# Attention in rounds: queries of three rounds projected earlier, heads scaled and values mixed a step later

## The chip, the cores and the metric

One Trainium2 chip, 8 cores. Each core computes one sequence of the batch of 8 by itself; no core talks to another. The metric is the device time of the slowest core in microseconds.

## The reference

Per core: one sequence x of 512 tokens by 128, fp32. An attention layer with one shared key/value head, then a mixture-of-experts layer, each behind a layer norm and added to x.

```python
q = x @ Wq; kv = x @ Wkv; k, v = jnp.split(kv, 2, axis=-1)      # 16 query heads of 64, one k, one v
q, k = apply_rope(pos, q), apply_rope(pos, k)
sim = einsum('bhid,bjd->bhij', q * scale, k)                    # causal mask, row maximum subtracted
out = einsum('bhij,bjd->bhid', softmax(sim), v) @ Wo
x = x + out; x = x + experts(layernorm(x))                      # top 2 of 8, LoRA on shared weights
```

## The kernel before

The attention part runs in 8 rounds. Rounds 0 to 3 serve the first 256 query tokens ("short": 128 or 256 keys under the causal mask), rounds 4 to 7 the last 256 ("long": 384 or 512 keys). A round serves four heads and has 4 steps; step n is round r = n // 4, place s = n % 4: 128 query tokens (l = s // 2) of two heads (p = s % 2). `step_of` (L63) gives these. The order of every engine is written out by hand in a loop over the 32 steps, one loop for VectorE (L710), one for ScalarE (L933), one for TensorE (L1238); the engines meet through semaphores. An instruction that waits holds up all that is behind it on its engine.

A step on its way: TensorE makes the scores (`score`, L1048 and L1050, keys split into a high and a low part); VectorE takes negated row maxima and writes the masked scores (`row_max`, L534); ScalarE takes exponents and row sums (`exponents`, L856); TensorE transposes the probabilities two steps later (`turn_probs(n - 2)`, L1062), ScalarE copies them out (`copy_turned`, L865), TensorE multiplies with the values one round later (`mix_values(r - 1, p)`, L1078, one call per half of the heads), into PSUM bank 7.

A round's queries on their way, all through PSUM bank 6 and one set of buffers: TensorE `project_queries` (L999), VectorE `scale_queries` (two multiplies by the cosine and sine tables, L474, L475), GpSimd `rotate` (two adds, L314, L315), TensorE `transpose_queries` (L1030), ScalarE `high_queries` (two copies, L840, L841), VectorE `split_queries` (two subtracts, L492, L494), which raises `q_ready`. All of a round's scores wait for it.

A round's softmax divisors: VectorE `row_reciprocal` (L544) each step, then `flip_inverse` (L550) at the start of the next round; the SP queue stores the 32-row result to DRAM (L270), waits, and reads it back spread over the partitions (L275, `inv_wide`); VectorE `scale_heads` (L566) multiplies the mixed values with it, TensorE `project_heads` (L1088) applies the output weights into bank 7, VectorE `add_to_x` (L555) adds that to x and frees bank 7: `mix_values(r - 1, 0)` waits for `x_added`.

```python
if s == 0 and r >= 2:                    # VectorE, L712
    scale_heads(r - 2)
row_max(n)
```

So in round r VectorE scales the heads of round r - 2, whose divisors were flipped in round r - 1. Score buffers: three in short rounds (score n waits for the row maxima of step n - 3), two in long ones. After the rounds comes the expert part, which the change does not touch.

## Time and profile before

| what | us |
|---|---|
| median of 3 runs | 140.2 (139.78 to 140.51) |
| the profiled execution's own time | 139.45 |
| its span, slowest core (5; core 7 equal) | 137.4 |
| spans of cores 0 to 7 | 135.4, 137.1, 135.3, 136.7, 136.8, 137.4, 137.0, 137.4 |
| PE / DVE / ACT / POOL busy, core 5 | 122.9 / 95.9 / 88.2 / 38.0 |

A span reaches from the first to the last instruction of a core; 2.05 us of the profiled execution's time lie around the longest. Busy times are averages over parts with different limits, and a busy TensorE is not one at its peak.

### The profile page before, as it was taken

To read this page: it belongs to the slowest core of one execution; us is meant where nothing else is said; L and a number is where in the kernel's file an instruction comes from. 1 tells how busy PE (TensorE), PEld (TensorE's weight loads), DVE (VectorE), ACT (ScalarE), POOL (GpSimd) and SP (SyncE) were. 2 spreads that over 40 slices of the span, in tenths; PEclk is the share of its full clock that TensorE was granted. 3 is DMA by queue.
4 is the path that set the end of the run, shared out by engine and by line. 5 is a ranking of instruction groups with operands and counts; after the bars stand their busy time and mean duration, and the time that the engine had idled before them with its cause. 6 is when DMAs were issued, how large, how long until landed. Compare 5 with 4: busy or idle time off the path is not lost.

```text
span 137.4 us, 2802 instructions; the slowest of 8 cores (135.3 to 137.4 us)
## 1 busy us (share of the span) xinstructions
PE 122.9 (89%) x896; PEld 104.6 (76%) x896; DVE 95.9 (70%) x357; ACT 88.2 (64%) x240; POOL 38.0 (28%) x64
## 2 busy tenths in 40 slices
PE   5855766996979979999999999999999999999991
PEld 5744755695776957896798788779799998999880
DVE  0778799576796796969896668865246997369423
ACT  3215998876868789999769789689514761088010
POOL 5117903206035072072219900000632000720000
PEclk9999999999999999999999999999999999999999
DMA  4799500200202002002002000200200000000101
GB/s 90 189 260 266 200 0 6 71 8 8 69 1 78 3 4 76 5 1 76 2 1 65 19 0 1 79 5 1 67 9 5 0 0 0 0 0 5 38 2 41
DMA packets 9343, 6.02 MB, mean 44 GB/s; under 512 B 1264, under 2 KB 8432, under 8 KB 9328
## 3 DMA queue, kind: packets, MB, share of 16 engines
q1 hardware_dynamic: 8768, 5.45, 14.1%
q10 hardware_dynamic: 560, 0.39, 1.2%
q8 instruction: 7, 0.11, 0.3%
q14 instruction: 8, 0.07, 0.2%
HBM read 5.54 MB, written 0.29 MB: 42 GB/s over the span
## 4 chain that ended last, share of the span: by engine, by line
PE 58%; DMA 13%; ACT 8%; DVE 8%; issue 5%; SPq 4%; POOL 1%; DVEq 0%; ACTq 0%; POOLq 0%
PE psum L1078 11%; PE psum L1062 9%; DMA inv_wide<-inverses 8%; PE psum L1119 7%; PE psum L1120 7%; PE psum L1121 7%; PE psum L1048 5%; ACT probs L856 4%; PE psum L1050 4%; DMA inverses<-inv_turned 3%; PE psum L1088 3%; SPq L270 2%; DMA x<-in_x 2%; DVE probs L534 2%; ACT probs_T L865 2%
## 5 line engine op out<-in xcount | busy, mean ns | idle before, releaser
L856 ACT ACTIVATE probs<-probs,neg_max 128x128 f32<-128x128 f32 (+3 forms) x64 | 35.2, 556 | 7.7 <-DVE neg_max L534 7.5
L534 DVE CUSTOM_DVE_ANT_0 probs<-psum,mask 128x128 f32<-128x128 f32 (+3 forms) x64 | 28.7, 486 | 8.0 <-PE psum L1050 7.8
L1048 PE MATMUL psum<-k_hi,q_split 128*128 128x256 f32 (+2 forms) x64 | 22.8, 368 | 2.7 <-DVE q_split L485 1.4
L865 ACT ACTIVATE probs_T<-psum 128x256 f32<-128x256 f32 (+3 forms) x32 | 22.2, 694 | 4.2 <-PE psum L1062 4.0
L1062 PE MATMUL psum<-ident,probs 128*128 128x128 f32 x160 | 22.8, 273 | 0.4 <-ACT probs_T L865 0.3
L1078 PE MATMUL psum<-probs_T,v 128*64 128x256 f32 (+1 forms) x192 | 20.6, 352 | 0.0
L1062 PEld LDWEIGHTS psum<-ident,probs 128*128 128x128 f32 x160 | 18.6, 141 | 2.3 <-issue 1.1
L1050 PE MATMUL psum<-k_lo,q_split 128*128 128x256 f32 (+2 forms) x64 | 19.9, 323 | 0.0
L1078 PEld LDWEIGHTS psum<-probs_T,v 128*64 128x64 f32 x192 | 12.4, 136 | 7.1 <-issue 2.0
L1048 PEld LDWEIGHTS psum<-k_hi,q_split 128*128 128x128 f32 x64 | 12.0, 188 | 5.5 <-issue 3.7
L314 POOL TENSOR_TENSOR q_rot<-q_cos,q_sin 128x256 f32<-128x256 f32 x6 | 4.4, 730 | 36.3 <-DVE q_sin L475 36.3
L1050 PEld LDWEIGHTS psum<-k_lo,q_split 128*128 128x128 f32 x64 | 12.1, 189 | 0.4
L856 ACT ACTIVATION_READ_ACCUMULATOR probs<-probs,neg_max 128x1 f32 x64 | 12.3, 191 | 0.0
L379 POOL TENSOR_TENSOR zm_hi<-mask_T,z_hi 128x256 fp32r<-128x256 f32 x4 | 2.9, 733 | 30.8 <-DVE zm_lo L653 30.8
L566 DVE TENSOR_TENSOR heads_T<-psum,inv_wide 128x512 f32<-128x512 f32 x8 | 5.5, 691 | 7.5 <-DMA inv_wide<-inverses 5.9
L902 ACT ACTIVATE gated<-psum 128x256 f32<-128x256 f32 x16 | 6.0, 385 | 7.0 <-PE psum L1121 6.7
L1030 PE MATMUL psum<-ident,q_rot 128*128 128x128 f32 x32 | 5.1, 283 | 4.8 <-POOL q_rot L315 4.3
L661 DVE TENSOR_TENSOR hidden<-gated,psum 128x256 f32<-128x256 f32 x16 | 6.6, 418 | 3.2 <-ACT gated L902 3.2
L1030 PEld LDWEIGHTS psum<-ident,q_rot 128*128 128x128 f32 x32 | 3.5, 140 | 6.6 <-POOL q_rot L315 5.7
L1088 PE MATMUL psum<-wo,heads_T 128*128 128x128 f32 x64 | 8.4, 274 | 0.0
L999 PE MATMUL psum<-wq,xnT 128*128 128x256 f32 x32 | 8.2, 379 | 0.0
L1088 PEld LDWEIGHTS psum<-wo,heads_T 128*128 128x128 f32 x64 | 8.0, 191 | 0.0
(166 smaller groups left out, 265.8 us busy)
## 6 DMA issues: line engine op xcount, KB each, us to landing
inv_wide<-inverses SPq DMA_DIRECT2D x16, 128.0 KB, 3.1
wo<-in_wo SPq DMA_DIRECT2D x1, 512.0 KB, 9.2
inverses<-inv_turned SPq DMA_DIRECT2D x32, 1.0 KB
wq<-in_wq SPq DMA_DIRECT2D x1, 256.0 KB, 6.4
w_gate<-in_w_gate SPq DMA_DIRECT2D x1, 256.0 KB, 8.3
w_up<-in_w_up SPq DMA_DIRECT2D x1, 256.0 KB, 7.2
b_gate<-in_b_gate SPq DMA_DIRECT2D x1, 256.0 KB, 7.4
b_up<-in_b_up SPq DMA_DIRECT2D x1, 256.0 KB, 6.9
```

The costliest lines, as they stand in the source:

```text
L534: nc.vector.tensor_tensor_reduce(out=probs[s][:, h, 0:(i + 1) * P], in0=scores(n)[:, h, 0:(i + 1) * P], in1=mask[:, S - (i + 1) * P:], sca ...
L856: nc.scalar.activation(at, at, ACT.Exp, bias=neg_max[:, s, h:h + 1], scale=-1.0, accum_out=row_sum[:, s, h:h + 1]).then_inc(exp_done, 1)
L865: nc.scalar.activation(probs_T[r % 2][:, 2 * p:2 * p + 2, 0:i + 1, l * P:(l + 1) * P], turned(m).rearrange("p h (j q) -> p h j q", q=P), A ...
L1030: last = nc.tensor.transpose(out, q_rot[:, 2 * s:2 * s + 2, :].rearrange("p h d -> p (h d)"), ident[:, :])
L1048: nc.tensor.matmul(out, q, k_hi[:, 0:seen_keys(i)], start=h == 0 or not together, stop=False, skip_group_check=True)
L1050: last = nc.tensor.matmul(out, q, k_lo[:, 0:seen_keys(i)], start=False, stop=h == 1 or not together, skip_group_check=True)
L1062: last = nc.tensor.transpose(turned(m)[:, h, j * P:(j + 1) * P], probs[s][:, h, j * P:(j + 1) * P], ident[:, :])
L1078: last = nc.tensor.matmul(mixed[h * DH:(h + 1) * DH, p * HS + lo:(p + 1) * HS], v[:, j, :], probs_T[r % 2][:, 2 * p + h, j, lo:HS], start= ...
L1088: last = nc.tensor.matmul(mixed[:, l * P:(l + 1) * P], heads_T[:, (p * HT + l) * P:(p * HT + l + 1) * P], wo[:, 2 * (r % COUPLES) + p, :], ...
L1119: nc.tensor.matmul(out, w_hi[n][:, at], hi, start=start, stop=False, **more)
L1120: nc.tensor.matmul(out, w_hi[n][:, at], lo, start=False, stop=False, **more)
L1121: return nc.tensor.matmul(out, w_lo[n][:, at], hi, start=False, stop=stop, **more)
```

## The change

It concerns rounds 2, 3 and 4 (the third to the fifth). `project_queries` and `scale_queries` of these move from place 0 of the round before to place 3 of the round before that; their `transpose_queries`, `high_queries` and `split_queries` move from place 2 of the round before to place 1. A projection now also waits until bank 6 is free (`q_ready`, r + 3). In rounds 2, 3 and 4 `scale_heads` moves from place 0, ahead of the row maxima, to place 1, behind them; `project_heads` and `add_to_x` from place 1 to 2; and `mix_values(r - 1, 0)` from place 2 to 3. No instruction is added or removed.

```diff
--- before.py
+++ after.py
@@ -65,6 +65,16 @@
     r, s = divmod(n, ROUND_STEPS)
     l, p = divmod(s, 2)
     return r, s, l, p, HT * (r // COUPLES) + l
+
+
+def early(r):
+
+    return 2 <= r <= COUPLES
+
+
+def heads_step(r):
+
+    return 2 if early(r) else 1
 
 
 def seen_keys(i):
@@ -709,19 +719,25 @@
             split_first_queries(1)
             for n in range(STEPS):
                 r, s, l, p, i = step_of(n)
-                if s == 0 and r >= 2:
+                if s == 0 and r > COUPLES:
                     scale_heads(r - 2)
                 row_max(n)
                 if n > 0:
                     row_reciprocal(n - 1)
                 if s == 0 and r >= 1:
                     flip_inverse(r - 1)
-                if s == 0 and 1 <= r < ROUNDS - 1:
+                if s == 0 and COUPLES < r + 1 < ROUNDS:
                     scale_queries(r + 1)
-                if s == 1 and r >= 2:
+                if s == 1 and early(r):
+                    scale_heads(r - 2)
+                if s == heads_step(r) and r >= 2:
                     add_to_x(r - 2)
-                if s == 2 and 1 <= r < ROUNDS - 1:
+                if s == 1 and early(r + 1):
                     split_queries(r + 1)
+                if s == 2 and COUPLES < r + 1 < ROUNDS:
+                    split_queries(r + 1)
+                if s == 3 and early(r + 2):
+                    scale_queries(r + 2)
                 if n == 0:
                     rotate_first_half(1)
                 if n == 2:
@@ -934,11 +950,13 @@
                 r, s, l, p, i = step_of(n)
                 if n == 3:
                     high_keys(1)
-                if n == 2 or (s == 2 and 1 <= r < ROUNDS - 1):
+                if n == 2 or (s == 2 and COUPLES < r + 1 < ROUNDS):
                     high_queries(r + 1)
                 if s >= 2:
                     copy_turned(n - 2)
                 exponents(n)
+                if s == 1 and early(r + 1):
+                    high_queries(r + 1)
                 if s < 2 and n >= 2:
                     copy_turned(n - 2)
 
@@ -1249,13 +1267,19 @@
                     transpose_queries(1)
                 if n == 3:
                     turn_keys(1)
-                if r == 1 and s == 0:
-                    pe.wait_ge(wq_loaded[2], 16)
-                if s == 0 and 1 <= r < ROUNDS - 1:
+                if s == 3 and early(r + 2):
+                    if r == 0:
+                        pe.wait_ge(wq_loaded[2], 16)
+
+                    pe.wait_ge(q_ready, r + 3)
+                    project_queries(r + 2)
+                if s == 1 and early(r + 1):
+                    transpose_queries(r + 1)
+                if s == 0 and COUPLES < r + 1 < ROUNDS:
                     project_queries(r + 1)
-                if s == 1 and r >= 2:
+                if s == heads_step(r) and r >= 2:
                     project_heads(r - 2)
-                if s == 2 and 1 <= r < ROUNDS - 1:
+                if s == 2 and COUPLES < r + 1 < ROUNDS:
                     transpose_queries(r + 1)
                 if r == COUPLES + 3 and s == 2:
                     rank_inputs(0)
@@ -1266,7 +1290,7 @@
 
                     pe.wait_ge(late_k_copied, 1)
                     pe.wait_ge(v_ready, 2)
-                if s == 2 and r >= 1:
+                if s == (3 if early(r) else 2) and r >= 1:
                     mix_values(r - 1, 0)
                 if s == 3 and r >= 1:
                     mix_values(r - 1, 1)
```

VectorE at the turn to round 2 and through its first three places (steps 8 to 10). L566/L576 scales heads, L550/L560 flips divisors, L474 and L475 (L484, L485) scale queries, L492 and L494 (L502, L504) split them, L555/L565 adds to x. Before:

```order
L566 TENSOR_TENSOR heads_T<-psum,inv_wide 128x512 [waits heads_in_psum,inv_spread0]
L534 ISA probs,neg_max<-psum,mask 128x128 [waits exp_done,probs_turned,scores_ready]
...
L544 RECIPROCAL row_inv<-row_sum 128x2 [waits exp_done]
L550 STREAM_TRANSPOSE inv_turned<-row_inv 128x32 [waits inv_ready]
L474 TENSOR_TENSOR q_cos<-psum,rope 128x512 [waits q_rotated,q_in_psum,rope_scaled]
L475 TENSOR_TENSOR q_sin<-psum,rope 128x512
L534 ISA probs,neg_max<-psum,mask 128x128 [waits exp_done,probs_turned,scores_ready]
...
L544 RECIPROCAL row_inv<-row_sum 128x2 [waits exp_done]
L555 TENSOR_TENSOR x<-psum,x 128x256 [waits wo_done]
L534 ISA probs,neg_max<-psum,mask 128x256 [waits exp_done,probs_turned,scores_ready]
...
L544 RECIPROCAL row_inv<-row_sum 128x2 [waits exp_done]
L492 TENSOR_TENSOR q_split<-psum,q_split 64x512 [waits q_high]
```

and with the change:

```order
L544 ISA probs,neg_max<-psum,mask 128x128 [waits exp_done,probs_turned,scores_ready]
...
L554 RECIPROCAL row_inv<-row_sum 128x2 [waits exp_done]
L560 STREAM_TRANSPOSE inv_turned<-row_inv 128x32 [waits inv_ready]
L544 ISA probs,neg_max<-psum,mask 128x128 [waits exp_done,probs_turned,scores_ready]
...
L554 RECIPROCAL row_inv<-row_sum 128x2 [waits exp_done]
L576 TENSOR_TENSOR heads_T<-psum,inv_wide 128x512 [waits heads_in_psum,inv_spread0]
L502 TENSOR_TENSOR q_split<-psum,q_split 64x512 [waits q_high]
L504 TENSOR_TENSOR q_split<-psum,q_split 64x512 [waits q_high]
L544 ISA probs,neg_max<-psum,mask 128x256 [waits exp_done,probs_turned,scores_ready]
...
L554 RECIPROCAL row_inv<-row_sum 128x2 [waits exp_done]
L565 TENSOR_TENSOR x<-psum,x 128x256 [waits wo_done]
L544 ISA probs,neg_max<-psum,mask 128x256 [waits exp_done,probs_turned,scores_ready]
```

The row maxima and the flip of the divisors now come ahead of the scaling of the heads; the scaling of queries has left this stretch for the end of the round before, and both splits stand ahead of the third place's row maxima.

TensorE in round 3 (from place 1 of it to the turn to round 4). L1088/L1106 projects heads, L1030 (in the change L1048) transposes queries, L1062/L1080 turns probabilities, L1078/L1096 mixes values; scores are L1048 before and L1066 in the change. Before, from step 13:

```order
L1048 MATMUL psum<-k_hi,q_split 128x256 [waits max_ready]
...
L1088 MATMUL psum<-wo,heads_T 128x128 [waits heads_T_ready]
...
L1062 MATMUL psum<-ident,probs 128x128 [waits probs_T_ready,exp_done]
...
L1048 MATMUL psum<-k_hi,q_split 128x256 [waits max_ready]
...
L1030 MATMUL psum<-ident,q_rot 128x128 [waits q_rotated]
...
L1062 MATMUL psum<-ident,probs 128x128 [waits probs_T_ready,exp_done]
...
L1078 MATMUL psum<-probs_T,v 64x256 [waits probs_T_ready,x_added]
...
L1048 MATMUL psum<-k_hi,q_split 128x256 [waits max_ready]
```

and with the change:

```order
L1066 MATMUL psum<-k_hi,q_split 128x256 [waits max_ready]
...
L1048 MATMUL psum<-ident,q_rot 128x128 [waits q_rotated]
...
L1080 MATMUL psum<-ident,probs 128x128 [waits probs_T_ready,exp_done]
...
L1066 MATMUL psum<-k_hi,q_split 128x256 [waits max_ready]
...
L1106 MATMUL psum<-wo,heads_T 128x128 [waits heads_T_ready]
...
L1080 MATMUL psum<-ident,probs 128x128 [waits probs_T_ready,exp_done]
...
L1066 MATMUL psum<-k_hi,q_split 128x256 [waits max_ready]
...
L1080 MATMUL psum<-ident,probs 128x128 [waits probs_T_ready,exp_done]
...
L1096 MATMUL psum<-probs_T,v 64x256 [waits probs_T_ready,x_added]
...
L1096 MATMUL psum<-probs_T,v 64x256 [waits probs_T_ready]
...
L1066 MATMUL psum<-k_hi,q_split 128x384 [waits k_ready,max_ready,q_ready]
```

The transposes of queries and the projection of heads have changed places, and both halves of the mixing stand at the end of the round, behind the last score.

## Rows read from the trace of the kernel before

**Rows 1.** The cores: span from first to last instruction, mean granted TensorE clock.

```profile
core 2: 135.3 us, clock 0.998
...
core 5: 137.4 us, clock 1.000
core 6: 137.0 us, clock 0.988
```

**Rows 2.** Timeline of PE, core 5: start us, us, engine, line, operation, count [idle before <-releaser].

```profile
19.26 0.39 PE L1048 MATMUL psum<-k_hi,q_split 128*128 128x256 f32 x1 [1.24 <-DVE q_split L494]
...
24.16 0.66 PE L1030 MATMUL psum<-ident,q_rot 128*128 128x128 f32 x4 [1.46 <-POOL q_rot L315]
...
28.03 1.02 PE L999 MATMUL psum<-wq,xnT 128*128 128x256 f32 x4
28.89 0.60 PE L1062 MATMUL psum<-ident,probs 128*128 128x128 f32 x4
29.25 0.36 PE L1048 MATMUL psum<-k_hi,q_split 128*128 128x256 f32 x1
...
29.80 1.05 PE L1088 MATMUL psum<-wo,heads_T 128*128 128x128 f32 x8
...
32.85 0.66 PE L1030 MATMUL psum<-ident,q_rot 128*128 128x128 f32 x4 [1.08 <-POOL q_rot L315]
...
41.49 0.66 PE L1030 MATMUL psum<-ident,q_rot 128*128 128x128 f32 x4 [1.04 <-POOL q_rot L315]
...
44.79 0.44 PE L1048 MATMUL psum<-k_hi,q_split 128*128 128x384 f32 x1
...
45.60 1.03 PE L999 MATMUL psum<-wq,xnT 128*128 128x256 f32 x4
...
50.47 0.66 PE L1030 MATMUL psum<-ident,q_rot 128*128 128x128 f32 x4 [0.45 <-POOL q_rot L315]
51.41 0.85 PE L1062 MATMUL psum<-ident,probs 128*128 128x128 f32 x6 [0.29 <-ACT probs_T L865]
...
55.58 0.45 PE L1048 MATMUL psum<-k_hi,q_split 128*128 128x384 f32 x1
```

**Rows 3.** Timeline of PE, core 2, the same columns.

```profile
19.36 0.38 PE L1048 MATMUL psum<-k_hi,q_split 128*128 128x256 f32 x1 [1.24 <-DVE q_split L494]
...
53.45 0.45 PE L1048 MATMUL psum<-k_hi,q_split 128*128 128x384 f32 x1
```

**Rows 4.** Timeline of PE, core 6.

```profile
20.26 0.39 PE L1048 MATMUL psum<-k_hi,q_split 128*128 128x256 f32 x1 [0.61 <-DVE q_split L494]
...
55.12 0.45 PE L1048 MATMUL psum<-k_hi,q_split 128*128 128x384 f32 x1
```

**Rows 5.** Timeline of DVE (VectorE), core 5.

```profile
21.22 0.21 DVE L550 STREAM_TRANSPOSE inv_turned<-row_inv 128x32 f32<-128x32 f32 x1
...
28.69 0.69 DVE L566 TENSOR_TENSOR heads_T<-psum,inv_wide 128x512 f32<-128x512 f32 x1 [0.94 <-DMA inv_wide<-inverses]
...
30.04 0.67 DVE L474 TENSOR_TENSOR q_cos<-psum,rope 128x512 f32<-128x512 f32 x1
...
34.87 0.69 DVE L494 TENSOR_TENSOR q_split<-psum,q_split 64x512 fp32r<-64x512 f32 x1
35.59 0.42 DVE L534 CUSTOM_DVE_ANT_0 probs<-psum,mask 128x256 f32<-128x256 f32 x1
...
36.28 0.16 DVE L544 RECIPROCAL row_inv<-row_sum 128x2 f32<-128x2 f32 x1
```

**Rows 6.** Timeline of ACT (ScalarE), core 5.

```profile
29.68 0.40 ACT L856 ACTIVATE probs<-probs,neg_max 128x128 f32<-128x128 f32 x1 [0.99 <-DVE neg_max L534]
...
30.46 0.58 ACT L865 ACTIVATE probs_T<-psum 128x512 f32<-128x512 f32 x1
...
33.54 0.59 ACT L840 ACTIVATE q_split<-psum 64x512 fp32r<-64x512 f32 x1 [0.58 <-PE psum L1030]
```

**Rows 7.** Timeline of POOL (GpSimd), core 5.

```profile
22.70 0.72 POOL L314 TENSOR_TENSOR q_rot<-q_cos,q_sin 128x256 f32<-128x256 f32 x1 [5.59 <-DVE q_sin L475]
```

## Prediction

> **What bounds the kernel now.** I read four views of the profiled execution, in this order. First the cores [rows 1]: two spans are some 2 us under the longest although all do the same work, so something that differs by core costs time. Then TensorE's timeline on core 5, the slowest [rows 2]: in the short rounds it is busy except for a stop in each round at the transposes of queries (idle 1.46, 1.08, 1.04 and, in round 4, 0.45 us, each released by GpSimd's rotation), and one of 0.29 us behind ScalarE. Then VectorE's timeline [rows 5] for what holds the rotation back: `scale_heads` at the head of the round sits idle 0.94 us until the divisors are back from DRAM, 28.69 against the flip at 21.22, a trip of 7.5 us; the scaling of queries stands behind it. Last, the same stretch on two other cores [rows 3, 4].
>
> The stretch that the change can alter begins where TensorE has been waiting for round 1's queries (step 4, call it A) and ends at the first scores of round 5 (step 20, call it B). Core 5 takes 55.58 - 19.26 = 36.3 us from A to B, core 2 53.45 - 19.36 = 34.1, core 6 55.12 - 20.26 = 34.9 [rows 2 to 4]. From B to the end of the span it is 137.4 - 55.6 = 81.8 on core 5, 81.9 on both others [rows 1 to 4]: behind B the cores are alike, so B decides the time. It also shows two reasons to be late at B: a late A (core 6, a full 1.0 us) and waits for divisors (core 5, 2.2 us more than core 2).
>
> **TensorE's own work between A and B.** A stop is 0.16 us longer from issue to issue than shown, since matmuls overlap: the projection shows 1.02 but the next operation starts 0.86 later [rows 2]. Five stops are so 4.32 + 5 x 0.16 = 5.1 us, and the work is 36.3 - 5.1 = 31.2. The change moves two transposes of probabilities (step 1's) from before A to behind it, since the new projection ahead of them waits for A: four take 29.25 - 28.89 = 0.36, so 0.3. Work now: 31.5. All else is a new set of stops. For these I follow the chains by the durations in the rows, on core 5's clock.
>
> **Stop 1, transposes in round 1.** Projection 0.86, turning 0.3, scores 0.55, turning 0.36, scores 0.55 [rows 2] bring TensorE from 19.26 to 21.9. The queries are in PSUM at 20.3; two multiplies of 0.67 that overlap a little, 1.2 in all [rows 5], two GpSimd adds of 0.72 [rows 7] and 0.15 of handing over end at 23.1. Stop 1.2, before 1.6.
>
> **Stop 2, the same in round 2.** The late turning of step 1 holds ScalarE: its exponents of step 3 start at 20.8, those of step 4 (two of 0.40, [rows 6]), a copy (0.58) and those of step 5 fill it to 24.25. Only then come the two high copies, 0.6 each [rows 6]; the second split (0.69, [rows 5]) ends at 26.25. Both splits now stand ahead of step 6's row maxima on VectorE. Two pairs of row maxima (36.28 - 35.59 = 0.69 each, [rows 5]) with their reciprocals bring VectorE to 27.9, scaling to 29.2, the rotation to 30.7. TensorE is there at 29.8. Stop 0.95, before 1.2.
>
> **Stop 3, mixing in round 3.** The rotation is in time here, saving 1.2. But the new order gives `mix_values(2, 0)` a wait of its own. Scores of step 13 start at 37.6 and are ready 0.75 later; ScalarE, still with step 12's exponents and a copy, takes those of step 13 at 39.1 and the first high copy at 39.9; splits run from 40.5 to 41.9, row maxima of step 14 and a reciprocal to 42.7, `add_to_x` (some 0.4, an estimate from the 0.42 of a 256-wide row maximum) to 43.1. On TensorE two scores, four transposes of queries (0.5), a full and two half turnings, the heads (1.05 shown, 0.9 to the next) and the scores of step 15 end at 41.7. Stop 1.4, where there was none. In round 2 the same chain is hidden by the projection (0.86), which round 3 lacks.
>
> **Stop 4, heads in round 4.** `project_heads(2)` comes behind the scores of step 18 and waits for `scale_heads(2)`, now behind step 17's row maxima. From the start of step 16's scores: VectorE 1.0 until they are ready, 1.0 for 384-wide row maxima (estimate from 0.69 for 256), 0.3 with the flip, 1.2 scaling queries, 1.0 row maxima, 0.7 heads, 5.2 in all; TensorE 0.8 (45.60 - 44.79), 0.86, 0.36, 0.8, 0.36, and 1.0 for 512 keys (estimate from 0.55 and 0.8) make 4.2. Stop 1.0, for 0.6 at this place before.
>
> **Stop 5, turning in round 4.** The late transposes push ScalarE's high copies ahead of the copy that frees the turning's PSUM: about 0.45, before 0.29 (0.45 with the overlap).
>
> **The sum.** Stops 1.2 + 0.95 + 1.4 + 1.0 + 0.45 = 5.0; A to B 31.5 + 5.0 = 36.5. The flip to scaled heads now has a round and a step, over 8 us, for the 7.5 us trip, so no core waits for DMA and all have about this distance: core 5 +0.2, core 2 +2.4, core 6 +1.6. The saving on the DMA-bound cores is used up by the new stops, and the cores that were free of the wait lose. The slowest is then one with a late A: core 6, 137.0 + 1.6 = 138.6, against 137.4. The profiled execution's time, 139.45, becomes 140.7. The runs' median is 0.75 above it; part of that may be DMA waits, which would vanish, so I add half: **141.1 us**.
>
> What bounds each stop: none can be under 0, and with the stops of core 2 (34.1 - 31.2 = 2.9) the distance is 34.4; above, one more wait like the longest seen, 1.6, gives 38.1. I take 36.5, the direct sum.
>
> The row of the flip and the scaled heads [rows 5] also meets a rule of the Trainium skill that speaks for the change: "DMA: Bandwidth & Descriptors", Rules for kernel authors, tells to issue a DMA early and wait for it late, so that its fixed cost lies beside compute. By that rule alone the time would be that of rival 1. The trace agrees that it is worth 2.2 us on core 5, and nothing on core 2.
>
> **The rivals.** *1, the stops shrink to core 2's (faster).* The change takes the DMA wait and the late rotation away, and ScalarE's and VectorE's queues turn out looser than I place them: stops 2.9 on all cores. Core 6 sets the time: 20.26 + 34.4 + 81.9 = 136.6, time 138.6, some 139.0 by the runs' median. It decides if stops 3 and 4 together are under 0.5 us. For it: core 2 does all this work with 2.9 us of stops under the old order. Against: it needs the splits done before ScalarE is free.
>
> *2, about even.* One of stops 3 and 4 is half as long: 140.2. For it: each rests on a chain of eight links of 0.1 us doubt.
>
> *3, TensorE's clock falls (slower still).* Core 6's mean clock of 0.988 over 137 us [rows 1] is 3.3 us at the lower level (1.2 GHz), and its A is 1.0 late. A second such spell, brought on by five stops in other places, adds 1.0: 142.1. Against: core 5 has 1.000 with stops of up to 1.46. The Trainium skill, "TensorE: Matmul & The Clock Gate", HAM oscillation, has the clock fall when matmul bursts are separated by idle time; by that this rival would come true, and core 5's row so far does not bear it out.
>
> **How the numbers follow.** About 0.5% (0.7 us) is what a measurement of this kernel can tell from no change. Forecast 0.45, rival 1 0.20, rival 2 0.25, rival 3 0.10. Of the forecast, 0.05 falls to within 0.5% (under 140.9), and of rival 2 0.03 to faster and 0.02 to slower: faster 0.23, same 0.25, slower 0.52. Range 139.0 to 142.3: from rival 1's upper half to rival 3.
>
> **What would show it.** In the profile of the changed kernel: `scale_heads` without idle time on a DMA in rounds 2 to 4 on every core; distance A to B about 36.5 and alike on all cores; stops at the transposes of rounds 1 and 2 of about 1 us and none in round 3; stops of about 1.4 us at the mixing of round 3, released by `add_to_x`, and 1 us at the heads of round 4. Cores 0 and 2's like, the early ones, longer than before. The forecast is wrong if the distance is under 35.5, or if the cores still differ by their DMA trips.

## The result, and the profile after

The change makes the kernel slower by 1.1%: 141.43 us (median of 7 runs, 140.86 to 143.46) beside 139.9 us for the kernel before on the same chip (7 runs, 139.7 to 142.48), a ratio of 1.0107 with a 95% interval of 1.0075 to 1.014. The forecast was 141.1. Some executions of any kernel here are in a slower state, with a lower clock on some cores; every ratio and its interval is taken without them, so a ratio can differ a little from that of the medians.

First the cores of the changed kernel, the same view as [rows 1]:

```profile
core 0: 138.8 us, clock 0.988
...
core 2: 138.3 us, clock 1.000
...
core 5: 138.5 us, clock 1.000
core 6: 138.2 us, clock 1.000
```

The two early cores are gone. All eight lie between 138.0 and 138.8 us, where before they lay between 135.3 and 137.4. Now TensorE's timeline on core 5, to be read against [rows 2]; the columns are the same, and the first row is A, the last B:

```profile
19.43 0.89 PE L1017 MATMUL psum<-wq,xnT 128*128 128x256 f32 x3 [1.55 <-DVE q_split L504]
...
23.46 0.66 PE L1048 MATMUL psum<-ident,q_rot 128*128 128x128 f32 x4 [1.32 <-POOL q_rot L325]
...
31.53 0.66 PE L1048 MATMUL psum<-ident,q_rot 128*128 128x128 f32 x4 [1.15 <-POOL q_rot L325]
...
39.03 0.66 PE L1048 MATMUL psum<-ident,q_rot 128*128 128x128 f32 x4 [0.24 <-POOL q_rot L325]
...
43.61 1.52 PE L1096 MATMUL psum<-probs_T,v 128*64 128x256 f32 x16 [0.89 <-DVE x L565]
...
50.29 1.16 PE L1106 MATMUL psum<-wo,heads_T 128*128 128x128 f32 x8 [0.90 <-DVE heads_T L576]
...
54.11 0.84 PE L1080 MATMUL psum<-ident,probs 128*128 128x128 f32 x6 [0.65 <-ACT probs_T L881]
...
56.34 0.44 PE L1066 MATMUL psum<-k_hi,q_split 128*128 128x384 f32 x1
```

From A to B core 5 takes 56.34 - 19.43 = 36.9 us, before 36.3. Cores 2 and 6, which answer to [rows 3, 4], follow in this order:

```profile
19.55 0.67 PE L1017 MATMUL psum<-wq,xnT 128*128 128x256 f32 x2 [1.55 <-DVE q_split L504]
...
56.45 0.45 PE L1066 MATMUL psum<-k_hi,q_split 128*128 128x384 f32 x1
```

```profile
19.41 0.89 PE L1017 MATMUL psum<-wq,xnT 128*128 128x256 f32 x3 [1.54 <-DVE q_split L504]
...
56.31 0.44 PE L1066 MATMUL psum<-k_hi,q_split 128*128 128x384 f32 x1
```

They take 36.9 us as well, where they took 34.1 and 34.9. On all eight cores the distance lies between 36.90 and 36.92. From B to the end it is 81.8 to 82.2 us, as before. Core 0, the slowest, is the one with a late A (20.08); 20.08 + 36.91 + 81.8 = 138.8.

VectorE's timeline on core 5, to be read against [rows 5]:

```profile
22.78 0.21 DVE L560 STREAM_TRANSPOSE inv_turned<-row_inv 128x32 f32<-128x32 f32 x1
...
31.45 0.69 DVE L576 TENSOR_TENSOR heads_T<-psum,inv_wide 128x512 f32<-128x512 f32 x1
```

From the flip to the scaled heads there are 8.7 us, and the second row names no idle time: the wait of 0.94 us for a DMA is gone, and on no core is there one in rounds 2 to 4. So the change does what it says. In its place TensorE has a stop at the mixing of round 3, one at the heads of round 4 and a longer one at the turning of round 4. Where the first of them comes from is seen on core 0, on ScalarE and VectorE:

```profile
40.61 0.39 ACT L872 ACTIVATE probs<-probs,neg_max 128x128 f32<-128x128 f32 x1
...
40.99 0.57 ACT L856 ACTIVATE q_split<-psum 64x512 fp32r<-64x512 f32 x1
41.59 0.59 ACT L857 ACTIVATE q_split<-psum 64x512 fp32r<-64x512 f32 x1
```

```profile
41.60 0.68 DVE L502 TENSOR_TENSOR q_split<-psum,q_split 64x512 fp32r<-64x512 f32 x1 [0.95 <-ACT q_split L856]
42.30 0.69 DVE L504 TENSOR_TENSOR q_split<-psum,q_split 64x512 fp32r<-64x512 f32 x1
43.02 0.42 DVE L544 CUSTOM_DVE_ANT_0 probs<-psum,mask 128x256 f32<-128x256 f32 x1
...
43.79 0.40 DVE L565 TENSOR_TENSOR x<-psum,x 128x256 f32<-128x256 f32 x1
```

VectorE waits for the high copy, which stands behind the exponents on ScalarE; both splits and a pair of row maxima follow, and only then the addition to x, which TensorE's mixing waits for. It issues at 44.25.

### The profile page after: what moved, and what is told of

Its sections match the earlier page's. It is cut to its first block, busy times and chain, and to the rows that moved or that the text cites. A ratio compares the mean times of both kernels' runs of the same rounds, so it can differ in the third digit from the quotient of the medians.

```text
span 138.8 us, 2803 instructions; the slowest of 8 cores (138.0 to 138.8 us)
## 1 busy us (share of the span) xinstructions
PE 123.4 (89%) x896; PEld 105.6 (76%) x896; DVE 96.4 (69%) x357; ACT 88.2 (64%) x240; POOL 38.0 (27%) x64
## 4 chain that ended last, share of the span: by engine, by line
PE 65%; DVE 16%; ACT 8%; issue 4%; POOL 2%; DMA 2%; ACTq 0%; DVEq 0%; POOLq 0%
PE psum L1096 12%; PE psum L1080 10%; PE psum L1137 7%; PE psum L1138 7%; PE psum L1139 7%; PE psum L1066 5%; PE psum L1068 4%; PE psum L1106 4%; ACT probs L872 4%; DVE probs L544 3%; PE psum L1048 3%; ACT probs_T L881 2%; PE psum L1017 2%; DMA x<-in_x 2%; DVE q_sin L485 2%
## 5 line engine op out<-in xcount | busy, mean ns | idle before, releaser
L1066 PE MATMUL psum<-k_hi,q_split 128*128 128x256 f32 (+2 forms) x64 | 23.4, 376 | 1.5 <-DVE q_split L495 1.5
L1080 PE MATMUL psum<-ident,probs 128*128 128x128 f32 x160 | 23.1, 275 | 0.9 <-ACT probs_T L881 0.7
L1080 PEld LDWEIGHTS psum<-ident,probs 128*128 128x128 f32 x160 | 18.7, 142 | 3.1 <-issue 2.0
L1096 PE MATMUL psum<-probs_T,v 128*64 128x256 f32 (+1 forms) x192 | 20.0, 350 | 0.9 <-DVE x L565 0.9
L1068 PE MATMUL psum<-k_lo,q_split 128*128 128x256 f32 (+2 forms) x64 | 20.4, 330 | 0.0
L1096 PEld LDWEIGHTS psum<-probs_T,v 128*64 128x64 f32 x192 | 12.4, 136 | 7.6 <-issue 1.7
L1066 PEld LDWEIGHTS psum<-k_hi,q_split 128*128 128x128 f32 x64 | 12.6, 197 | 3.6 <-issue 3.2
L1068 PEld LDWEIGHTS psum<-k_lo,q_split 128*128 128x128 f32 x64 | 12.6, 197 | 0.3
L1106 PE MATMUL psum<-wo,heads_T 128*128 128x128 f32 x64 | 8.5, 276 | 0.9 <-DVE heads_T L576 0.9
L576 DVE TENSOR_TENSOR heads_T<-psum,inv_wide 128x512 f32<-128x512 f32 x8 | 5.5, 685 | 5.4 <-DMA inv_wide<-inverses 3.1
L1106 PEld LDWEIGHTS psum<-wo,heads_T 128*128 128x128 f32 x64 | 8.0, 191 | 1.3 <-DVE heads_T L576 1.3
L1048 PE MATMUL psum<-ident,q_rot 128*128 128x128 f32 x32 | 5.5, 300 | 3.3 <-POOL q_rot L325 3.0
L502 DVE TENSOR_TENSOR q_split<-psum,q_split 64x512 fp32r<-64x512 f32 x7 | 4.8, 684 | 4.2 <-ACT q_split L856 4.1
```

The source lines that it names most:

```text
L1066: nc.tensor.matmul(out, q, k_hi[:, 0:seen_keys(i)], start=h == 0 or not together, stop=False, skip_group_check=True)
L1068: last = nc.tensor.matmul(out, q, k_lo[:, 0:seen_keys(i)], start=False, stop=h == 1 or not together, skip_group_check=True)
L1080: last = nc.tensor.transpose(turned(m)[:, h, j * P:(j + 1) * P], probs[s][:, h, j * P:(j + 1) * P], ident[:, :])
L1096: last = nc.tensor.matmul(mixed[h * DH:(h + 1) * DH, p * HS + lo:(p + 1) * HS], v[:, j, :], probs_T[r % 2][:, 2 * p + h, j, lo:HS], start= ...
L1106: last = nc.tensor.matmul(mixed[:, l * P:(l + 1) * P], heads_T[:, (p * HT + l) * P:(p * HT + l + 1) * P], wo[:, 2 * (r % COUPLES) + p, :], ...
```

## The experiments

The theory was: the wait for the divisors costs the late cores up to 2.2 us; moving the heads takes it away; moving both the heads and the queries makes queues on VectorE and ScalarE in which TensorE waits for more than was saved. The main rival was that one of the two moves alone is harmless, so that the loss has one source that can be undone. The distance from A to B is used throughout, since it doesn't depend on how late a core is at A. In all of them the kernel before was run beside the others; its median was 139.9 to 140.3.

**Queries alone.** The projection, scaling, turning and splitting of queries move as in the change; heads and mixing stay.

```diff
-                if s == 0 and 1 <= r < ROUNDS - 1:
+                if s == 0 and COUPLES < r + 1 < ROUNDS:
                     scale_queries(r + 1)
...
+                if s == 1 and early(r + 1):
+                    split_queries(r + 1)
...
+                if s == 3 and early(r + 2):
+                    scale_queries(r + 2)
```

> Only the queries of rounds 2 to 4 move; heads are scaled, projected and mixed as before. Chain theory: scale_heads stands ahead of the row maxima again, so cores with a slow DMA trip wait for it (idle time on a DMA in rounds 2 and 3), and the first flip comes some 1.3 us later than before, since the early projection holds up TensorE and VectorE at round 1. A to B about 37 on such cores, 35 to 36 on the others; time 140.5 to 142, not better than the full change. Rival (the moved queries are free or help, and the moved heads alone cost the time): A to B on cores without a DMA wait 34 or less, time 139.9 or less.

Measured: 143.04 us, ratio 1.0174 (1.0128 to 1.022), above the 140.5 to 142 that were expected and no better than the whole change (1.0107, up to 1.014; the two intervals just overlap). A to B is 35.6 to 37.9 us, and the cores differ again. On VectorE of core 7:

```profile
31.87 0.69 DVE L576 TENSOR_TENSOR heads_T<-psum,inv_wide 128x512 f32<-128x512 f32 x1 [1.65 <-DMA inv_wide<-inverses]
```

With the scaling of queries ahead of it, the divisors have no more time than before, and the heads still wait for them, 0.3 to 1.65 us, on every core in some round. Two cores had a late A on top (21.65 and 22.62; the second with a mean clock of 0.963), and their spans are 141.0; this is why the time lies above what the distance gives.

**Heads alone, in rounds 2 to 4.** The other half: scaling at place 1, projection and addition at place 2, the first mixing at place 3.

```diff
-                if s == 0 and r >= 2:
+                if s == 0 and r >= 2 and not early(r):
                     scale_heads(r - 2)
...
-                if s == 1 and r >= 2:
+                if s == 1 and early(r):
+                    scale_heads(r - 2)
+                if s == heads_step(r) and r >= 2:
                     add_to_x(r - 2)
```

> Only the heads of rounds 2 to 4 (scale, project, add) and the first half of the mixing move; queries as before. Chain theory: no wait for divisors on any core, no stop of 1.3 us twice at the transposes of rounds 1 and 2 beyond the 1.6 of round 1 as before, the stop of 1.0 us at the heads of round 4 stays as in the full change. A to B 34.5 to 35.5 and alike on all cores; time 138.9 to 139.9, a little faster than before. Rival (the moved heads alone cost the time): A to B 36 or more, time 141 or more.

Measured: 140.16 us, ratio 1.0033 (0.9995 to 1.0072). A to B is 35.5 to 35.7 on all cores and no core waits for a DMA, but the 34.5 to 35.5 that were expected are just missed, and the time of 138.9 to 139.9 is missed too. TensorE and VectorE on core 5:

```profile
32.38 1.16 PE L1100 MATMUL psum<-wo,heads_T 128*128 128x128 f32 x8 [0.70 <-DVE heads_T L576]
...
40.62 1.16 PE L1100 MATMUL psum<-wo,heads_T 128*128 128x128 f32 x8 [0.92 <-DVE heads_T L576]
```

```profile
29.96 0.69 DVE L484 TENSOR_TENSOR q_cos<-psum,rope 128x512 f32<-128x512 f32 x1
30.57 0.68 DVE L485 TENSOR_TENSOR q_sin<-psum,rope 128x512 f32<-128x512 f32 x1
31.17 0.28 DVE L544 CUSTOM_DVE_ANT_0 probs<-psum,mask 128x128 f32<-128x128 f32 x1
...
31.66 0.67 DVE L576 TENSOR_TENSOR heads_T<-psum,inv_wide 128x512 f32<-128x512 f32 x1
```

The heads now stand behind both multiplies of the queries and a pair of row maxima, and TensorE stops at them in rounds 2, 3 and 4 (0.70, 0.92, 0.89). I hadn't seen the first two.

**Heads alone, in rounds 2 and 3.** As above with `early(r)` true for 2 and 3 only.

```diff
-    return 2 <= r <= COUPLES
+    return 2 <= r <= COUPLES - 1
```

> As the run with the heads alone, but only for rounds 2 and 3; in round 4 the heads are scaled at place 0 as before. Chain theory: the stop at the heads of round 4 goes, if the divisors of round 2 are back by then (flip to scaled heads one round of 8 us against a trip of 7.5), so another 0.5 to 1.0 us is gained over that run: A to B 34 or less, time 138.5 to 139.2. Rival (that stop only hides another wait right behind it): the same time as with rounds 2 to 4.

Measured: 140.39 us, ratio 0.9987 (0.9955 to 1.002). A to B is 34.6 to 34.8, 0.9 less than with round 4 moved too: the stop at round 4's heads is gone and that at the turning is down from 0.65 to 0.28. The stops of 0.70 and 0.95 at the heads of rounds 2 and 3 remain. The expected 34 us or less was missed by these two, and the expected time (138.5 to 139.2) as well. A shorter distance on the cores with the longest one (34.8 here, 36.3 before) didn't shorten the time: in the profiled execution the slowest core was core 3, which was at A only at 22.83, with a mean clock of 0.963. Whether a late A decides in the other executions too no trace shows.

**The change without its part in round 4.** `scale_heads(2)` and what follows it stand where they stood before.

```diff
-                if s == 0 and r > COUPLES:
+                if s == 0 and r >= COUPLES:
                     scale_heads(r - 2)
...
-                if s == 1 and early(r):
+                if s == 1 and 2 <= r < COUPLES:
                     scale_heads(r - 2)
```

> The full change, but in round 4 the heads are scaled at place 0, projected at place 1, and values mixed at places 2 and 3 as before. Chain theory: the stops of 1.0 us at the heads and 0.8 us at the turning in round 4 go or shrink to what they were before (0.5 to 0.6 and 0.45): A to B falls from 36.9 to 35.5 to 36.2, time from 141.4 to 140.0 to 140.8. Rival: these stops only hide others, time within 0.3 us of the full change.

Measured: 141.59 us, ratio 1.009 (1.005 to 1.013). Six cores take 35.8 us, 1.1 less than the change: stops 4 and 5 are gone but for 0.27 at the turning, so the distance fell as was expected (to 35.5 to 36.2). But on two cores the wait for the divisors is back, as VectorE of core 1 shows, and they take 37.0 and 36.6:

```profile
46.77 0.69 DVE L576 TENSOR_TENSOR heads_T<-psum,inv_wide 128x512 f32<-128x512 f32 x1 [2.27 <-DMA inv_wide<-inverses]
```

The slowest core decides, and so nothing is gained in time (140.0 to 140.8 were expected).

**No wait for the divisors, old order.** `scale_heads` multiplies by ones that are ready, so the division by the row sums is left out of the output; the trip through DRAM is still made and no engine that computes waits for it (SyncE waits for its own earlier read instead).

```diff
-                dve.wait_ge(inv_spread[r % 2], 32 * (r // 2 + 1))
...
-                                              ("l m", inv_wide[r % 2][:, :, :])))
+                                              ("l m", ones[:, :, :])))
```

> The kernel before, but scale_heads multiplies with a buffer of ones and does not wait for the divisors, which still make their whole trip (left out: the division by the row sums). Chain theory: no idle time on a DMA on any core, A to B 33.9 to 34.2 on all, time 138.3 to 139.2: what the DMA trip costs the kernel before is 1 to 1.5 us, and the change should have gained that. Rival (the DMA wait only hides another wait at the same place): A to B on the slow cores stays over 35, time within 0.5 of before.

Measured: 138.69 us, ratio 0.9893 (0.9825 to 0.9961). A to B is 33.9 to 34.2 us on all eight cores and the spans are 135.2 to 136.0. TensorE's transposes of queries on core 4:

```profile
32.84 0.66 PE L1032 MATMUL psum<-ident,q_rot 128*128 128x128 f32 x4 [0.23 <-POOL q_rot L317]
...
40.67 0.66 PE L1032 MATMUL psum<-ident,q_rot 128*128 128x128 f32 x4 [0.22 <-POOL q_rot L317]
```

So what made the cores of the kernel before differ between A and B was this wait and nothing else, core 2 was indeed a core without it (core 0 is the other), and without it the old order would gain 1.1% (0.4 to 1.75%, from three executions).

**A longer trip, old and new order.** SyncE makes one more small read and waits for it before it reads the divisors back, in both kernels.

```diff
                 sp.wait_ge(inv_stored, 16 * P // BLOCK * (r + 1))
+                sp.dma_start(side_read[:, :], gate_dram).then_inc(delay, 16)
+                sp.wait_ge(delay, 16 * (r + 1))
```

> The kernel before with one more small read on the SP queue, waited for, in the trip of the divisors of each round (some 2 us, an estimate from the 7.5 us trip with its three transfers). Chain theory: every short round waits for it, three times 1.3 to 2 us on all cores, A to B 38 to 42, time 143 to 147. Rival (the trip has slack in the kernel before too): time within 1 us of before.

> The changed kernel with the same extra read in the trip. Chain theory: a trip of some 9.5 us against 8.7 us from flip to scaled heads in rounds 2 and 3; the excess of 0.8 falls partly into VectorE's idle time of 0.95 us ahead of the splits. A to B 36.9 to 38.0, time 141.4 to 142.5, clearly less hurt than the kernel before. Rival (the changed kernel depends on the trip as much as before): time 144 or more.

Measured: in the old order 148.23 us, ratio 1.0585 (1.0511 to 1.0658), A to B 37.4 to 42.3, with waits of 1.1 to 3.8 us in each of rounds 2 to 4. In the new order 144.05 us, ratio 1.0299 (1.023 to 1.0368), A to B 36.9 to 38.1: between A and B only round 2 still waits for the divisors, 0.2 to 1.9 us. On six cores, with 1.1 us at most, that costs nothing or 0.4, since VectorE would be idle ahead of the splits anyway; on the two others, with 1.3 and 1.9, it costs 0.6 and 1.2. So the change does make this stretch much less sensitive to the trip. Its time was expected at 141.4 to 142.5 and missed, because the part behind B, where the order is the old one, took 82.8 to 85.7 us instead of 81.8. The row to see is TensorE's on core 3:

```profile
104.52 1.27 PE L1109 MATMUL psum<-wo,heads_T 128*128 128x128 f32 x8 [1.79 <-DVE heads_T L579]
```

Here the last heads wait for their divisors; in the changed kernel TensorE comes to this place (102.52 on core 5) with no idle time.

The old order with the longer trip shows one thing more, on core 5. First the windows (stretch, its length, busy time and count of PE, PEld, DVE, ACT and POOL, then the granted clock of TensorE, DMA share and GB/s), then TensorE's row:

```profile
30.00:33.00 3.00, 1.09 (x10) 0.89 (x9) 1.50 (x8) 0.54 (x3) 0.00 (x0) 1.00 0.01 2
33.00:36.00 3.00, 2.45 (x14) 2.16 (x13) 2.75 (x13) 2.18 (x8) 1.76 (x4) 0.54 0.01 1
36.00:39.00 3.00, 3.00 (x24) 2.27 (x24) 1.55 (x3) 2.17 (x6) 0.35 (x1) 0.89 0.02 1
```

```profile
32.21 1.16 PE L1091 MATMUL psum<-wo,heads_T 128*128 128x128 f32 x8 [1.91 <-DVE heads_T L569]
```

Behind a stop of 1.91 us the granted clock goes to about one half (1.2 GHz) for some 3 us. The same is seen on core 7 behind a stop of 1.84 (0.61 from 52 to 56 us), on core 6 behind one of 1.42 (0.52 from 55 to 58 us; cores 1 and 3 have the same stop, 1.42 and 1.41, and keep 1.00) and, in the new order, on core 3 behind the one of 1.79 above (0.68 from 104 to 108 us). On core 4 a stop of 1.93 left it at 1.00. A longer wait can thus be paid for a second time.

**The heads behind the transposes of queries.** If the trouble is that the heads delay the queries' rotation, they could be projected later still: scaled at the end of place 0 (rounds 2 and 3), projected behind the transposes of place 2, added behind the splits.

```diff
+                if s == 2 and early(r):
+                    add_to_x(r - 2)
...
                     transpose_queries(r + 1)
+                if s == 2 and early(r):
+                    project_heads(r - 2)
```

> Queries as before; in rounds 2 and 3 the heads are scaled at the end of place 0, behind the scaling of queries, projected in place 2 behind the transposes of queries, added behind the splits, and mixed in place 3. Chain theory: the two stops of 0.7 and 0.95 us at the heads that stay when these are scaled at place 1 go or fall under 0.3 each; A to B 33.5 to 34.2 on all cores against 34.7, time 138.3 to 139.2, faster than both kernels by 0.6 to 1.2 per cent against before. Rival (the trip is too long for this place): idle time on a DMA in round 2 on some cores, A to B 35 or more on these.

Measured: 141.15 us, ratio 1.01 (1.006 to 1.0141), A to B 36.6 to 36.8, where 33.5 to 34.2 were expected: a clear miss, and not by the rival either, as no core waits for a DMA in rounds 2 and 3. TensorE comes to the transposes earlier by the heads' 0.9 us, but the rotation is no earlier, so it stops there 1.1 us in rounds 2 and 3; and the addition behind the splits stops the mixing 0.75 us twice. The heads were useful cover for the rotation.

**The flip first.** The smallest edit: in the old order `scale_heads` of rounds 2 to 4 goes behind the row maxima and the flip of place 0.

```diff
-                if s == 0 and r >= 2:
+                if s == 0 and r > COUPLES:
                     scale_heads(r - 2)
...
                     flip_inverse(r - 1)
+                if s == 0 and 2 <= r <= COUPLES:
+                    scale_heads(r - 2)
```

> The kernel before, with one call moved: in rounds 2 to 4 scale_heads stands behind the row maxima and the flip of the divisors of place 0, ahead of the scaling of queries. All else as before. Chain theory: the flip no longer waits for the trip before it, so three trips no longer add up, and the trip has 7.8 + 0.2 us; with 7.5 us it is hidden, with 8.4 (first trip of two cores) it costs 0.4 once. The queries' scaling has waited for the projection at this place anyway. A to B 33.9 to 34.5 on all cores, time 0.7 to 1.1 per cent under before, as with the ones. Rival (what matters is where the queries' scaling stands, and it is as late as ever): A to B 35 to 36.3 on slow cores, time equal to before.

Measured: 140.23 us, ratio 1.0036 (0.9998 to 1.0074). No core waits for a DMA, and all take 35.4 to 35.6 us: the cores are even, but above the early cores of before by 1.3 to 1.5, and above the 33.9 to 34.5 that were expected: the rival came true. VectorE and TensorE of core 0:

```profile
29.33 0.65 DVE L566 TENSOR_TENSOR heads_T<-psum,inv_wide 128x512 f32<-128x512 f32 x1
29.89 0.68 DVE L474 TENSOR_TENSOR q_cos<-psum,rope 128x512 f32<-128x512 f32 x1
```

```profile
32.73 0.66 PE L1032 MATMUL psum<-ident,q_rot 128*128 128x128 f32 x4 [0.63 <-POOL q_rot L315]
```

Scaling the heads takes 0.6 us in the one chain that has no slack there (projection, two multiplies, rotation, transposes), so each of rounds 2 and 3 has a stop of 0.62 us in place of 0.23, and round 4 one of 0.18 where there was none.

**Heads at the end of place 0.** From the last two: the heads must neither stand ahead of the scaling of queries nor behind the next row maxima. In rounds 2 and 3 they are scaled right behind `scale_queries`, projected at place 2 ahead of the transposes, and the first mixing is at place 3. Queries and round 4 stay as before.

```diff
                     scale_queries(r + 1)
-                if s == 1 and r >= 2:
+                if s == 0 and early(r):
+                    scale_heads(r - 2)
+                if s == heads_step(r) and r >= 2:
                     add_to_x(r - 2)
```

> As the run with the heads of rounds 2 and 3 alone, but VectorE scales them at the end of place 0, behind the scaling of queries; TensorE projects them at place 2 ahead of the transposes as there. Chain theory: the stops at the heads (0.7 and 0.95 us) fall to 0.1 to 0.4; part of it comes back as a stop at the transposes of at most 0.3. A to B 33.8 to 34.5, time 0.5 to 1 per cent under before. Rival (row maxima of place 1, now 0.6 us later, become the chain): A to B 34.7 or more.

Measured: 139.45 us beside 139.88, ratio 0.9926 (0.9888 to 0.9965): faster than both kernels. TensorE of core 2, from A to B:

```profile
18.98 0.38 PE L1060 MATMUL psum<-k_hi,q_split 128*128 128x256 f32 x1 [1.24 <-DVE q_split L504]
...
23.88 0.66 PE L1042 MATMUL psum<-ident,q_rot 128*128 128x128 f32 x4 [1.48 <-POOL q_rot L325]
...
30.82 1.16 PE L1100 MATMUL psum<-wo,heads_T 128*128 128x128 f32 x8 [0.21 <-DVE heads_T L576]
...
38.57 1.16 PE L1100 MATMUL psum<-wo,heads_T 128*128 128x128 f32 x8 [0.42 <-DVE heads_T L576]
...
52.81 0.45 PE L1060 MATMUL psum<-k_hi,q_split 128*128 128x384 f32 x1
```

That is 33.8 us; six cores take 33.6 to 33.8, less than any core of the kernel that never waits (33.9 to 34.2). The stops are not shorter; the two mixings of a round now follow each other, which costs TensorE less (see the next section). Cores 5 and 7 take 34.2 and 35.1, since in round 4, which is left as it was, they wait 0.44 and 1.15 us for the divisors.

**Round 4 with the flip first.** On top of the last one, the wait of cores 5 and 7 is taken away in the way of the smallest edit.

```diff
                     flip_inverse(r - 1)
+                if s == 0 and r == COUPLES:
+                    scale_heads(r - 2)
```

> The best version so far (heads of rounds 2 and 3 scaled at the end of place 0) with round 4's scale_heads moved behind the row maxima and the flip of its place 0, which takes away the last place where a slow trip holds up row maxima (1.15 us on one core there). Chain theory: no idle time on a DMA over 0.2 us, A to B 33.6 to 34.2 on all cores instead of 33.6 to 35.05; time 138.3 to 139.3, up to 0.3 per cent under that version. Rival (in the long round the 0.6 us of scaling ahead of the queries costs as much as the wait did on one core): A to B 34.2 or more on all cores, no gain over it.

Measured: 139.64 us, ratio 0.9937 (0.990 to 0.997). It was run on another chip, beside a kernel before of 140.33. Now seven cores take 34.1 to 34.3 and one 34.4: even, but each pays the 0.4 us. Within the intervals it is the same as the last one, and no better.

**The change with its splits later.** In the full change, does stop 3 vanish if the splits stand behind the row maxima of place 2, ahead of the addition?

```diff
+                if s == 2 and early(r + 1):
+                    split_queries(r + 1)
                 if s == heads_step(r) and r >= 2:
                     add_to_x(r - 2)
-                if s == 1 and early(r + 1):
-                    split_queries(r + 1)
```

> The full change with one call moved: VectorE splits the queries at place 2, behind that place's row maxima, not at place 1. Chain theory (the splits hold up the row maxima and add_to_x while VectorE waits for ScalarE): the stop at the transposes of round 2 falls from 1.3 to about 0.6, the one at the mixing of round 3 from 1.46 to about 0.7; A to B 35.0 to 35.8, time 139.6 to 140.6. Rival (ScalarE's high copies alone set both stops): A to B within 0.3 of 36.9, time as the full change.

Measured: 141.78 us, ratio 1.0146 (1.0099 to 1.0193), A to B 37.2 to 37.3. TensorE of core 0:

```profile
27.34 1.13 PE L1017 MATMUL psum<-wq,xnT 128*128 128x256 f32 x4 [0.69 <-DVE q_split L504]
...
31.41 0.65 PE L1048 MATMUL psum<-ident,q_rot 128*128 128x128 f32 x4 [0.34 <-POOL q_rot L325]
...
35.34 1.13 PE L1017 MATMUL psum<-wq,xnT 128*128 128x256 f32 x4 [0.79 <-DVE q_split L504]
```

Stop 2 falls from 1.16 to 0.34 and stop 3 from 0.90 to 0.24 (with 0.40 ahead of the turning before it, where there was 0.13), but the projections now wait for the splits, 0.69 and 0.79: the bank they write to is free only then. The stops moved, and neither the expectation (35.0 to 35.8) nor its rival (within 0.3 of 36.9) came true. With the queries two rounds ahead, the chain from one projection to the next (multiplies, rotation, transposes, high copies, splits, the bank free again) takes 8.0 us (27.34 to 35.34), more than the 7.83 from transposes to transposes in the old order with nobody waiting for the divisors (40.67 - 32.84 in the run with the ones).

The two parts taken together, in us from A to B:

| | heads as before | heads moved |
|---|---|---|
| queries as before | 33.9 to 36.3 | 35.5 to 35.7 |
| queries moved | 35.6 to 37.9 | 36.9 |

Beside the 33.9 of a core without a wait, the heads in their new place cost 1.6 us, and the queries 1.7 on the best core, on which a wait of 0.34 us for the divisors is left in it. A core that waits as core 5 did before gets only 36.3 - 35.6 = 0.7 us from the heads' move.

## Why the prediction was right, and which of its terms missed

The forecast came out: slower, 141.43 for 141.1, through a distance of 36.9 for 36.5 that is alike on all cores, and a slowest core that is one with a late A (138.8 for 138.6). Below that level two of its terms were mis-sized, the stops by 1.4 us too small and TensorE's own work by 1.0 us too large; that they nearly cancelled is luck, and so is part of the match of the slowest core, which was to be core 6 with an A 1.0 us late and is core 0 with one 0.65 us later than core 5's. The stops on core 0, shown idle time and the overlap together (0.16 us, 0.10 where a turning stands ahead of a mixing):

| place | predicted | measured |
|---|---|---|
| 1, transposes in round 1 | 1.2 | 1.46 |
| 2, transposes in round 2 | 0.95 | 1.32 |
| transposes in round 3 | 0 | 0.40 |
| 3, mixing in round 3 | 1.4 | 1.29 |
| 4, heads in round 4 | 1.0 | 1.06 |
| 5, turning in round 4 | 0.45 | 0.81 |
| sum | 5.0 | 6.4 (with 0.1 at a projection) |

*The new stops 3 and 4*, on which the sign rested, are within 0.11 us, and they are released by what was named: the addition to x (shown 0.90; 0.3 of the 1.29 lie ahead of the turning at 42.95 that stands before it) and the scaled heads. Taking round 4's part back removed stops 4 and 5 and 1.1 us.

*Stops 1 and 2* were placed right and 0.3 and 0.4 us too short. For stop 2 VectorE on core 0 shows a wait that the prediction left out, ahead of the scaling of queries:

```profile
29.23 0.17 DVE L554 RECIPROCAL row_inv<-row_sum 128x2 f32<-128x2 f32 x1 [0.45 <-ACT probs L872]
```

The reciprocal needs ScalarE's row sums of the step before, and the prediction let it run at once. In round 3 the rotation was said to be in time, and wasn't by 0.4. *Stop 5* was 0.4 us too short.

*TensorE's own work* was put at 31.5 and is 36.9 - 6.4 = 30.5. The new order puts the two mixings of a round next to each other, and turnings next to scores, and the prediction priced both as before. On TensorE of core 0 in round 2:

```profile
34.47 0.38 PE L1080 MATMUL psum<-ident,probs 128*128 128x128 f32 x2
34.60 0.36 PE L1066 MATMUL psum<-k_hi,q_split 128*128 128x256 f32 x1
...
36.34 1.52 PE L1096 MATMUL psum<-probs_T,v 128*64 128x256 f32 x16
37.79 0.39 PE L1066 MATMUL psum<-k_hi,q_split 128*128 128x256 f32 x1
```

Two mixings take 37.79 - 36.34 = 1.45 us where twice 0.80 was counted, and this comes three times; a half turning with scores behind it takes 0.13 where 0.31 was counted, three times as well. That makes 3 x 0.15 + 3 x 0.18 = 1.0 us. A long turning in round 4 saves 0.2 more in the same way, and 0.3 go again, as two projections and the heads of round 4 take 0.1 us longer each behind a stop.

*The half of 0.75* that was added from the profiled execution to the median: the profiled execution of the changed kernel took 140.86, and the median of seven runs lies 0.57 above it. 0.4 was forecast. Its reason (DMA waits that vanish) is not shown: no waits are left in the changed kernel's profile, and the spread of its executions stays; in most of them the slowest core has a mean clock of 0.984 to 0.988, as core 0 has here, but where its A lies no trace shows.

*Rival 1* would have had stops of 2.9 us, and they are 6.4. It was to be decided by stops 3 and 4, under 0.5 us together, and they are 2.35; stops 1 and 2 stayed besides, since the queries' chain has no room two rounds ahead. But its number wasn't out of reach: with only the heads moved, and to another place, the distance is 33.8 on six cores. The rule behind it, in the Trainium skill's "DMA: Bandwidth & Descriptors", Rules for kernel authors, to issue a DMA early and wait for it late, is borne out as to the wait (0.94 us on core 5 before, none now on any core) and not as to the time (1.1% slower); with the wait late in a place where nothing queues behind it, it gives 0.7%.

*Rival 2*, stop 3 or 4 half as long, did not happen. *Rival 3*, the clock, did not either, but it was nearer than its chance of 0.10 lets one think. In the changed kernel seven of eight cores have a mean granted clock of 1.000 with stops of up to 1.3 us in six places, and core 0's low spell lies ahead of A (0.63 from 16 to 19 us, 1.00 behind it). With the longer trip the clock did fall behind A, on four of sixteen cores (eight in either order), behind stops of 1.42 to 1.91 us. The Trainium skill's "TensorE: Matmul & The Clock Gate", HAM oscillation, has the clock fall when idle time separates bursts of matmuls: those four cores agree, core 4 with its stop of 1.93 does not, and the changed kernel's shorter stops didn't bring it about.

What stays open. Which cores are late at A, and by how much, differs from run to run. Mostly the granted clock is near one half on such a core between 16 and 20 us, but core 1 of the kernel with the queries alone had 1.00 there and came at 21.65, and core 3 of the change with its splits later had 1.00 and came at 21.21. Why the trip of the divisors takes some cores up to 8.4 us and others less than 6.5 the runs don't say, nor why a stop of 1.93 us left the clock alone and one of 1.42 did not.

## What to carry to other kernels

When engines run in fixed orders, a wait that is moved later is only gone if nothing on the other engines queues behind the moved instruction; write down for each chain (here the queries') how much slack its tightest pass has, and put the late instruction where that chain isn't. Measure such a change by the distance between two fixed points on every core, not by the span alone: a core that has no wait before shows what the new order itself costs, and core 2 told here what the change costs where it has nothing to save (forecast 2.4 us, measured 2.8). Take one part of a two-part change at a time; here the better half, scaled one pair of row maxima earlier and left alone in round 4, was worth 0.7% (0.35 to 1.1%), and no form with the other half in it, the queries two rounds ahead, was faster than the kernel before.

## What the runs showed of the hardware

- Without a wait for a DMA the cores are nearly identical in time: 36.90 to 36.92 us from A to B on eight cores, and 33.9 to 34.2 with the wait taken out of the old order.
- Mixings that follow each other are cheaper than apart (1.45 us for two, 0.80 for one), and the small transposes take 0.13 or 0.31 us by what stands behind them: 128x128 turnings followed by scores overlap with them, followed by the 64-wide mixing they don't.
- A small store, and the read that spreads it over the partitions, takes in round 2 of the kernel before 7.5 to 8.4 us on six cores and at most 6.5 on the two others (core 0: 27.89 - 21.44, with no wait); where rounds 3 and 4 wait for it, it takes 6.7 to 7.4. One more small read in that trip costs the old order 5.9%. The slowest trip, from VectorE's rows of core 7, is 29.74 - 21.31:

```profile
21.31 0.21 DVE L550 STREAM_TRANSPOSE inv_turned<-row_inv 128x32 f32<-128x32 f32 x1
...
29.74 0.69 DVE L566 TENSOR_TENSOR heads_T<-psum,inv_wide 128x512 f32<-128x512 f32 x1 [1.90 <-DMA inv_wide<-inverses]
```

- In the changed kernel the one core whose clock is low between 16 and 19 us comes 0.3 to 0.9 us late at A (20.08 beside 19.23 to 19.79). Four cores of other runs, with the clock near one half in part of the time from 8 or 10 us on (mean 0.961 to 0.964), come at 21.6 to 22.8. Two cores came late (21.2 and 21.65) with the clock at 1.00, so a low clock isn't the only cause.
- Stops of 1.4 to 1.9 us were followed by some 3 us at the lower clock on four of sixteen cores with the longer trip, and as long ones on other cores were not; between A and B of the other twelve kernels no low stretch followed stops of up to 1.5 us.
